# Second layers in column groups with transposes back, and shifted copies of the input made by DMA

**Trace summary.** How to read it: one execution, slowest core, us unless ns; L and a number is a source line. 1 busy time by engine, 2 the same in 40 slices (tenths; PEclk the granted TensorE clock), 3 DMA queues, 4 the chain that set the end, 5 groups by cost and what they waited for, 6 DMA issues and landing times.

```text
span 3391.1 us, 53347 instructions
## 1 busy us (share of the span) xinstructions
PE 3213.7 (95%) x16568; PEld 2536.8 (75%) x16568; DVE 2645.4 (78%) x4573; ACT 2429.2 (72%) x3879; POOL 1899.2 (56%) x2816
## 2 busy tenths in 40 slices
PE   0788999999999999999999999999999999999988
PEld 0556777777777777777777777777777787777766
DVE  5146888888888888888888888888888877888887
ACT  1346777777777777777777777787777777777665
POOL 3555566556656556565665566566554444454443
PEclk9978999999999999999999999999999999999999
DMA  5323555555554655555555555556544444545554
GB/s 143 104 58 89 124 121 124 123 126 118 132 119 113 142 123 122 118 130 124 118 128 122 123 122 132 118 114 141 123 101 98 106 105 98 109 104 115 108 120 102
DMA packets 282758, 394.78 MB, mean 116 GB/s; under 512 B 32704, under 2 KB 257584, under 8 KB 257808
## 3 DMA queue, kind: packets, MB, share of 16 engines
q1 hardware_dynamic: 280800, 388.82, 51.1%
q10 hardware_dynamic: 1680, 2.54, 0.3%
HBM read 278.84 MB, written 69.21 MB: 103 GB/s over the span
## 4 chain that ended last, share of the span: by engine, by line
PE 81%; DVE 6%; ACT 2%; issue 1%; DMA 0%; SPq 0%; POOL 0%; ACTq 0%; DVEq 0%; POOLq 0%
PE PP L1084 28%; PE CP L1034 11%; PE PP L1086 9%; PE OP L1048 9%; PE TP L1065 6%; PE OP L1022 5%; PE PX L1078 3%; PE PP L1088 3%; PE PP L1087 3%; PE HP L988 2%; DVE PX L860 1%; PE HP L984 1%; DVE T L857 1%; DVE XO L910 1%; DVE XS L936 1%
## 5 line engine op out<-in xcount | busy, mean ns | idle before, releaser
L623 POOL TENSOR_TENSOR XL<-XO,XH 64x774 fp32r<-64x774 f32 x384 | 705.6, 1837 | 867.7 <-ACT XH L722 848.3
L1084 PE MATMUL PP<-XL,WA 128*128 128x512 f32 x4608 | 1165.8, 397 | 0.0
L1084 PEld LDWEIGHTS PP<-XL,WA 128*128 128x128 f32 x4608 | 873.3, 190 | 196.9
L731 ACT ACTIVATE SZ<-PX 64x512 f32<-64x512 f32 x512 | 304.7, 595 | 457.5 <-DVE PX L860 452.9
L1034 PE MATMUL CP<-WT,K 128*128 128x512 f32 x1024 | 546.0, 616 | 55.2 <-ACT WT L737 29.1
L857 DVE SCALAR_TENSOR_TENSOR T<-PP,cbias,CB 128x512 f32<-128x512 f32 x512 | 378.1, 738 | 273.9 <-PE PP L1088 270.2
L1086 PE MATMUL PP<-XH,WB 128*128 128x512 f32 x1536 | 443.2, 396 | 0.0
L860 DVE SCALAR_TENSOR_TENSOR PX<-PX,VEC,T 128x512 f32<-128x512 f32 x512 | 388.5, 759 | 18.1
L1048 PE MATMUL OP<-K,D 128*128 128x32 f32 x3072 | 394.6, 272 | 4.2 <-ACT D L760 4.1
L910 DVE TENSOR_TENSOR XO<-PX,SZ 64x512 f32<-64x512 f32 x512 | 350.0, 684 | 48.7 <-ACT SZ L731 32.7
L1048 PEld LDWEIGHTS OP<-K,D 128*128 128x128 f32 x3072 | 378.9, 194 | 11.7 <-issue 11.2
(11 more groups left out here) (148 smaller groups left out, 4884.8 us busy)
## 6 DMA issues: line engine op xcount, KB each, us to landing
CB<-ce_maps SPq DMA_DIRECT2D x256, 512.0 KB, 6.4
XO<-in_x SPq DMA_DIRECT2D x120, 576.0 KB, 5.9
out<-XO SPq DMA_DIRECT2D x128, 512.0 KB, 4.2
XC<-in_x SPq DMA_DIRECT2D x112, 512.0 KB, 4.4
HW<-E SPq DMA_DIRECT2D x512, 56.0 KB, 2.0
HW<-E SPq DMA_DIRECT2D x512, 7.5 KB, 2.0
HL<-LE SPq DMA_DIRECT2D x128, 56.0 KB, 5.6
LC<-in_x SPq DMA_DIRECT2D x5, 1024.0 KB, 11.6
```

The costliest lines, as they stand in the source:

```text
L623: nc.gpsimd.tensor_tensor(XL[0:C, lines], XF[:, lines], XH[0:C, lines].bitcast(f32), ALU.subtract).then_inc(lo_made, 1)
L1084: nc.tensor.matmul(acc[:], WA[:, tap], XL[:, o + dr:o + dr + 2, dc:dc + W], start=(tap == 0), stop=False)
```

**Old kernel.**

| | before |
|---|---|
| time, median of 3 | 3400.87 us (3397.27 to 3404.55) |
| profiled execution | 3392.86 us, span 3391.1 us |
| TensorE matmul (PE) busy | 3213.7 us, 95% |
| VectorE (DVE) busy | 2645.4 us, 78% |
| ScalarE (ACT) busy | 2429.2 us, 72% |
| GpSimd (POOL) busy | 1899.2 us, 56% |
| DMA, mean busy share of the queue of SyncE | 51.1% |
| granted clock of TensorE | 0.987 |

**Reference program.**

```python
xg = x.mean(axis=1, keepdims=True)
gx, gy = conv(xg, sobel_x, pad=1), conv(xg, sobel_y, pad=1)
slope = jnp.sqrt(gx * gx + gy * gy + 1e-06)
terrain = jnp.tile(concat([xg, slope, gx / (slope + 1e-06), gy / (slope + 1e-06)]), (1, C, 1, 1))
h = lrelu(bn_eval(conv(terrain, tfp_w1, tfp_b1), bn1_g, bn1_b))
flow_pref_logits = conv(h, tfp_w2, tfp_b2)              # second layer, 64 -> 8
cur = flow_pref_logits
for _ in range(3):
    w = jax.nn.softmax(cur, axis=1)
    u = concat([w, flow_pref_logits])
    d = lrelu(bn_eval(conv(u, fuc_w1, fuc_b1, pad=1), bn2_g, bn2_b))
    cur = cur + conv(d, fuc_w2, fuc_b2)                 # second layer, 32 -> 8
final_fw = jax.nn.softmax(cur, axis=1)
convergence = jax.nn.sigmoid(calculate_inflow(final_fw))
entropy = -jnp.sum(final_fw * jnp.log(final_fw + 1e-08), axis=1, keepdims=True) / math.log(8.0)
gully, ridge = jnp.split(conv(x, carver_w, carver_b, pad=1), 2, axis=1)
fused = conv(concat([x, convergence * gully, entropy * ridge]), fusion_w, fusion_b)
return x + fused
```

**Modification.** The second layers take their weights as the stationary operand and the activations as the moving one. Each product writes 32 partitions of the bank HP, four (or two) products to a group: the logits of a block in slots 7 of 8, the tiles of rounds 1 and 2 in slots 2, those of round 0 in slots 5. ScalarE copies the group from HP to KT and adds the bias there, and four transposes bring it to OP with pixels on partitions. The additions of the bias on GpSimd go. XS has no casts: GpSimd issues two transfers a piece that copy the already rounded XH. The last round and all behind it stand four slots later. The activation D has four buffers and V none; T, ACC and CUR have one buffer less each.

```diff
-SOFT_AT = (9, 22, 35, 48)
+SOFT_AT = (9, 22, 35, 52)
+UPDATE_AT = {1: 22, 2: 35, 3: 51}
...
-MAPS_AT = 59
-TURN_MAPS_AT = 62
-MAIN_AT = 65
+MAPS_AT = 63
+TURN_MAPS_AT = 66
+MAIN_AT = 69
+
+
+GROUP_AT = {7: "logits", 2: (1, 2), 5: (0,)}
...
-LO = 2
+LO = 1
...
+    def make_group(self, s):
+
+        kind = GROUP_AT.get(s % 8)
+        if kind is None:
+            return None
+        if kind == "logits":
+            b = s // 8
+            return ("logits", b) if 0 <= b < self.NB else None
+        tiles = {}
+        for n, r in enumerate(kind):
+            for g in range(2):
+                p = CONV_AT[r, g]
+                e = p + (s - p) % 8
+                b = (s - e) // 8
+                if 0 <= b < self.NB:
+                    tiles[2 * n + g] = (r, b, g)
+        return ("tiles", tiles) if tiles else None
...
+            def pair_columns(b, q):
+
+                n = b * PREP + q
+                pool.wait_ge(hi_made, HI * n + 1)
+                lines = slice(max(2, q * PSL), q * PSL + PSL)
+                into = slice(lines.start - 2, lines.stop - 2)
+                for k in range(2):
+                    pool.dma_start(XS[k * C:k * C + C, into], XH[0:C, lines, k:k + W]).then_inc(columns_made[q], 16)
...
-                    lines_s = slice(max(2, q * PSL), q * PSL + PSL)
-                    pool.wait_ge(hi_made, HI * n + 1)
+                    pair_columns(b, q)
                     nc.gpsimd.tensor_tensor(XL[0:C, lines], XF[:, lines], XH[0:C, lines].bitcast(f32),
                                             ALU.subtract).then_inc(lo_made, 1)
-                    nc.gpsimd.tensor_copy(XS[0:C, lines_s], XF[:, lines_s, 0:W]).then_inc(lo_made, 1)
...
+            def read_group(s):
+
+                kind, what = S.group[s]
+                lanes, bias = slice(0, P), VEC[:, 9:10]
+                if kind == "tiles":
+                    lanes, bias = slice(min(what) * 4 * FL, (max(what) + 1) * 4 * FL), VEC[:, 8:9]
+                act.wait_ge(hp_made, S.hp_no["group", s])
+                if S.group_no[s] > 1:
+                    act.wait_ge(op_made, S.group_no[s] - 1)
+                nc.scalar.activation(KT[lanes], HP[lanes, :], ACT.Identity, bias=bias[lanes]).then_inc(hp_read, 1)
...
+                if s - 1 in S.group:
+                    read_group(s - 1)
...
                         act.wait_ge(cp_read, n)
-                        if rn > 2:
-                            act.wait_ge(op_made, rn - 2)
-                        nc.scalar.activation(D[:, rn % 2], V[:, rn % 2], ACT.Prelu, alpha=0.2).then_inc(d_made, 1)
+                        nc.scalar.activation(D[:, rn % 4], D[:, rn % 4], ACT.Prelu, alpha=0.2).then_inc(d_made, 1)
                 if s in S.soft:
...
-                    if rn > 2:
-                        dve.wait_ge(d_made, rn - 2)
-                    nc.vector.scalar_tensor_tensor(V[:, rn % 2], CP[:], GB[:, 2:3], LC[:, (2 * b + g) % 8], ALU.mult,
+                    if rn > 4:
+                        dve.wait_ge(hp_made, taken_by[rn - 4])
+                    nc.vector.scalar_tensor_tensor(D[:, rn % 4], CP[:], GB[:, 2:3], LC[:, (2 * b + g) % 8], ALU.mult,
                                                    ALU.add).then_inc(cp_read, 1)
...
-                        dve.wait_ge(base_made, base_no[r - 1, b])
-                        src = OP[:, 0:OWN].rearrange("p (h c k) -> p c h k", c=2, k=FL)
-                        nc.vector.tensor_tensor(by_pixel(cur(b)), src, by_pixel(cur(b)), ALU.add).then_inc(updated, 1)
+                        first = [j for j, tile in S.group[s - 1][1].items() if tile == (r - 1, b, 0)][0]
+                        src = OP[:, first * P:first * P + OWN].rearrange("p (h c k) -> p c h k", c=2, k=FL)
+                        if r == 1:
+                            was = own("lw", b)
+                            if b >= 4:
+                                dve.wait_ge(exp_in, S.soft_no[3, b - 4])
+                            dve.wait_ge(rows_done["lw"], b + 1)
+                        else:
+                            was = by_pixel(cur(b))
+                            dve.wait_ge(exp_in, S.soft_no[r - 1, b])
+                        nc.vector.tensor_tensor(by_pixel(cur(b)), src, was, ALU.add).then_inc(updated, 1)
 
                 m = S.tile_at(s - 1)
...
-                piece = S.piece_at(s)
-                if piece is not None:
-                    b, q = piece
-                    if q % 3 == 0:
-                        dve.wait_ge(x_loaded[q // 3], x_count[b, q // 3])
-                    if b > 0:
-                        dve.wait_ge(sums_made, (b - 1) * TPB + PIECE_FREE[q] + 1)
-                    lines = slice(max(2, q * PSL), q * PSL + PSL)
-                    nc.vector.tensor_copy(XS[C:P, lines], XF[:, lines, 1:1 + W]).then_inc(right_made, 1)
...
-            def logits(s):
-
-                before = S.hp.get(s - 1)
-                if before is None or before[0] != "hidden":
-                    return
-                b, q = before[1:]
-                n = 4 * b + q
-                op_free(s)
-                pe.wait_ge(hp_read, S.hp_no[before])
-                for w in range(4):
-                    col = OWN + (w * QPX + 2 * q) * FL
-                    made = nc.tensor.matmul(OP[:, col:col + 2 * FL], HD[:, n % 2, w * P:w * P + P], W2P[:], start=True,
-                                            stop=True)
-                made.then_inc(lg_made, 1)
...
-            def update(s):
-
-                tile = S.conv.get(s - 1)
-                if tile is None or tile[0] == "lc":
-                    return
-                r, b, g = tile
-                rn = S.round_no[tile]
-                op_free(s)
-                pe.wait_ge(d_made, rn)
+            def second_layers(s):
+
+                kind, what = S.group[s]
+                n = S.hp_no["group", s]
+                pe.wait_ge(hp_read, n - 1)
+                if kind == "logits":
+                    for q in range(4):
+                        made = nc.tensor.matmul(HP[32 * q:32 * q + 32, :], W2P[:], HD[:, q], start=True, stop=True)
+                else:
+                    pe.wait_ge(d_made, max(S.round_no[tile] for tile in what.values()))
+                    for j, tile in what.items():
+                        made = nc.tensor.matmul(HP[32 * j:32 * j + 32, :], K2[:], D[:, S.round_no[tile] % 4], start=True,
+                                                stop=True)
+                made.then_inc(hp_made, 1)
+
+            def turn_back(s):
+
+                kind, what = S.group[s]
+                pe.wait_ge(hp_read, S.hp_no["group", s])
+                op_free(s + 1)
+                lo, hi = (0, 4) if kind == "logits" else (min(what), max(what) + 1)
+                lanes = slice(32 * lo, 32 * hi)
                 for w in range(4):
-                    col = g * P + w * 4 * FL
-                    made = nc.tensor.matmul(OP[:, col:col + 4 * FL], D[:, rn % 2, w * P:w * P + P], K2[:], start=True,
-                                            stop=True)
+                    if kind == "logits":
+                        dst = OP[:, w * P:w * P + P]
+                    else:
+                        dst = OP[:].rearrange("p (j n) -> p j n", n=P)[:, lo:hi, w * 32:w * 32 + 32]
+                    made = nc.tensor.transpose(dst, KT[lanes, w * P:w * P + P], ID[lanes, lanes])
                 made.then_inc(op_made, 1)
...
-                nc.tensor.matmul(acc[:], WC[:, 0], XS[:, o + 2:o + 4], start=False, stop=False)
+                nc.tensor.matmul(acc[:], WC[:, 0], XS[:, o:o + 2], start=False, stop=False)
...
                 conv(s)
                 turn(s + 1)
-                logits(s)
-                update(s)
+                if s - 1 in S.group:
+                    turn_back(s - 1)
                 if s in S.hp:
                     hp(S.hp[s])
                 m = S.tile_at(s)
                 if m is not None:
                     main(m)
+                if s in S.group:
+                    second_layers(s)
```

More of the change, by code:

```diff
@@ L95, in __init__ @@
         self.hp, self.hp_no = {}, {}
+        self.group, self.group_no = {}, {}
         self.chunk = {}
@@ L98, in __init__ @@
         for k in range(1, self.bands):
-            at = 64 * k - 96
+            at = 64 * k - 92
             for c in range(2 * CCHUNKS):
@@ L126, in __init__ @@
                 hp = ("maps", mb)
-            k = (s + 30) // 64
-            if (s + 30) % 64 == 0 and 0 < k < self.bands:
+            k = (s + 28) // 64
+            if (s + 28) % 64 == 0 and 0 < k < self.bands:
                 hp = ("mean", k)
@@ L132, in __init__ @@
                 self.hp_no[hp] = len(self.hp_no) + 1
+            group = self.make_group(s)
+            if group is not None:
+                self.group[s] = group
+                self.group_no[s] = len(self.group_no) + 1
+                self.hp_no["group", s] = len(self.hp_no) + 1
+    def make_group(self, s):
[14 more added lines that the diff above has]
```

(90 more changed lines are left out.)

**After the run.** The kernel now needs 3.3% more time.

The kernel takes 3509.2 us (3505.18 to 3514.88) against 3399.07 us before: a ratio of 1.0333, with an interval from 1.0315 to 1.0351. It is slower by about 110 us. The profiled execution took 3508.63 us, its span is 3506.8 us.

What follows compares the result with a forecast made beforehand. The prediction took TensorE to bound the kernel: from 3399.07 us, cheaper second layers save 96 us, while four more slots and new waits give back about 20 us. It named 3310 us, range 3150 to 3430.

Steps and rivals of the forecast that it cites:

- TensorE bounds the kernel before: Where the change acts, 1500 to 2440 us: TensorE busy for 932.5 of 940 us, VectorE 775.6, ScalarE 719.1.
- The price of the second layers in groups: Second layers on TensorE: 8.4 us a block falls to 6.9 us, saving 96 us over 64 blocks.
- Some new waits give back about 20 us: Transposes back wait for ScalarE's copy; together with four more slots at the start this costs about 20 us.
- What VectorE and GpSimd lose in casts is off the path: Casts of 331.4 us on VectorE and 308.5 us on GpSimd go, without bearing on the path that sets the end.
- ScalarE has room: ScalarE gains three copies a block and can take them, being busy for 719.1 of 940 us.
- The strongest way to be slower: Column groups run one after another: 9.9 us a block, adding 96 us and four slots, about 3510 us; slower overall 0.19.
- Late transfers of XS: Transfers filling XS arrive late, which would also show as a slower kernel; no size or chance of its own.
- Four more slots: At the start, before the main tiles run: four extra slots at about 3 us each, as an estimate.
- The new transfers: 134 MB to XS beside 388.8 MB: about 18 points more of the DMA engines' share, which fits.

**Why the prediction was wrong.**

The prediction was 3310 us, faster; measured were 3509.2 us, slower.

- **TensorE bounds the kernel before: right.** It was busy for 932.5 of 940 us. In the kernel after it was busy for 841.1 us only.
- **The price of the second layers in groups: the term was mis-sized, on the cautious side.** It took the two records of a product as not overlapping with each other and the order as strict, 2.15 us for a group of four and 1.29 us for one of two. Both took 1.0 us from start to start. With transposes back the second layers fell from 8.35 to about 4.2 us a block (1.98 + 1.00 + 1.25 us), not to 6.9 us. Over 64 blocks TensorE was freed of 265 us, not 96 us. (Its busy time fell by 189 us only, since in it the end of a product that a wait follows counts in full.) The Trainium skill, "TensorE: Matmul & The Clock Gate", Part 3, states 2.38 times for three column tiles of 32; here four products of 0.86 us in 1.0 us are 3.4 times, so this trace agrees that they run at the same time.
- **"Some new waits give back about 20 us": the step that failed.** All else but the second layers went from 40.84 to 46.44 us of TensorE's time a block, and 0.7 us of wait stood inside the groups: 6.3 us a block, about 400 us over 64 blocks, against 265 us gained. The result has the sign of that difference. With GpSimd's subtraction ahead of its transfers, all else took 43.6 us a block and the wait inside the groups was gone: 3.5 of the 6.3 us were the hold that follows here.
- **What VectorE and GpSimd lose in casts is off the path, so filling XS by transfers in place of the casts was taken as neutral: wrong, and this is the main cause of the slower time.** The sum asked whether GpSimd has room for 12 issues a block (it has, 57% busy) and not whom they meet. GpSimd issued its two transfers ahead of its subtraction (XF less XH, the rest XL); together they moved it by 1.27 us, into VectorE's normalization of the softmax. That went from 764 to 1542 ns in the mean, 102 of 256 took over 2.5 us where one did before, and what TensorE awaits from VectorE came later. With the subtraction ahead of the transfers, and nothing else changed, the kernel took 3313.5 us, and TensorE's waits for the activation D and for the copy of the groups to KT fell from 51.5 to 2.9 of 940 us; with the transfers issued by SyncE it took 3312.5 us. Each takes away about 196 us, and either makes the kernel 2.4% faster than before. The hint was in the trace before: the same operation ran between 424 and 2805 ns, and of 256 it took 0.42 us in all 69 cases where GpSimd was idle.
- **The rule on it.** The Trainium skill, "SBUF — State Buffer", section "SBUF: two separate sides", says of the port pair shared by VectorE and GpSimd that "The shared pair is an exclusive lock, not a bandwidth split", and counts among those that take it a VectorE operation with two SBUF inputs beside a GpSimd operation that reads SBUF. The traces agree: the normalization has two SBUF inputs, the subtraction reads SBUF, and in the kernels before and after nearly all held normalizations end 0.28 to 0.29 us after a GpSimd operation does. They go further in one point, as one normalization of 3.83 us stood through an issue, a subtraction and an addition.
- **"ScalarE has room": right as a sum, wrong in its place.** ScalarE is 73% busy, but the copy to KT, the read of LC (the part of each round's convolution that comes from the logits) and the two table loads of 1.28 us of the maps meet in neighbouring slots. With the subtraction first TensorE still waited 32.1 of 940 us for LC; with that read moved ahead of the exponential of the maps it waited 3.1 us and the kernel took 3279.5 us. This is where a part of the rest of the gain went.
- **The groups by themselves.** With the second layers in groups and the casts kept, the kernel took 3417.7 us, 0.7% slower than before, and the chain was spread over three engines (TensorE 28%, ScalarE 27%, VectorE 24%): the groups alone don't pay. Against that run the transfers with the subtraction first are worth 104 us (3313.5 us), so with the groups in place the casts were on the path.
- **The strongest way to be slower named the wrong reason.** Groups that run one after another were priced at 3510 us; the time came out there by luck, as the groups ran together. Late transfers of XS, named beside it, did not occur: TensorE's waits for them in the whole span were 1.3 us.
- **The smaller terms.** Four more slots were put at about 12 us; the first main tile started 15.3 us later (331.2 against 315.9 us). The new transfers were put at about 18 points of the DMA engines' share; they took 27.4, and with the same bytes issued by SyncE the kernel took 3312.5 us, so they were not what made it slower. The terms add up to about 3325 us, 15 us above the 3310 us that were named.

What stays open: whether GpSimd's issue itself ever holds VectorE, or only the operations right behind it. Most rows speak for the second. With the issue behind the subtraction, 104 normalizations ended during the issue, and of the 60 products of the entropy (same shape, two SBUF inputs) that began during one, 59 took at most 0.43 us. With the transfers put into the kernel before, ahead of the subtraction, 33 of the 35 normalizations that began during the first of two issues took at most 0.43 us. But in the kernel after, 38 that began there, with 0.71 to 0.95 us to go until the subtraction, waited for the subtraction all the same. And of the 265 us that TensorE is freed of, 116.5 us (3396.0 less 3279.5 us) are had with both orders mended; the rest sits in waits that were not taken apart.

**What to carry to other kernels.**

Work that leaves the busiest engine is worth what the next chain allows, so price the waits of the new chain slot by slot, not by the mean load of each engine. When GpSimd gets something new to do, look at what VectorE does at that moment: a spread between shortest and mean time of a VectorE operation with two SBUF inputs is the sign, and the order inside GpSimd's slot can decide more than the amount. Issued from SyncE, which has no arithmetic behind the transfers, the same bytes came with no normalization over 2.03 us.

**What was not expected of the hardware.**

- Four 512-column float32 products with 32 output lanes each took 1.0 us together, two took 0.98 us, one with 128 lanes 0.86 us.
- A VectorE operation of 0.42 us was held for up to 3.95 us through three GpSimd instructions in a row, while the same one behind a subtraction that an issue followed was let go after 1.0 us.
- The same 134 MB of transfers brought the landing of the logits' halo from 1.9 to 2.5 us in one arrangement of slots and from 5.6 to 8.0 us in another, with the clock granted at 0.50 behind the wait.
